# Filler matmuls between the stages of an attention and pooled-attention kernel, and row sums moved ahead of a projection's third term

**Profiler page.** The page is one execution under the profiler, slowest core; times in us unless marked ns, Lnnn a source line. Parts: engine busy times, 40 slices in busy tenths (PEclk is TensorE's granted clock), DMA queues, the critical chain, the costliest instruction groups (busy, mean ns, idle before and its releaser), DMA issues.

```text
span 2532.8 us, 62453 instructions
## 1 busy us (share of the span) xinstructions
PE 2454.7 (97%) x27054; PEld 782.1 (31%) x27054; DVE 2155.1 (85%) x1386; ACT 2262.0 (89%) x2510; POOL 456.6 (18%) x652
## 2 busy tenths in 40 slices
PE   8999999989999999999999999999899999999998
PEld 3222222242222222344442222222422222223443
DVE  6899999969999999796578999999799999997954
ACT  7999999979999999566589999999799999994663
POOL 0222222202222222110002222222022222220200
PEclk9999999999999999999999999999999999999999
DMA  3777777716777777201227777777177777771011
GB/s 113 148 147 143 147 147 144 147 44 136 145 148 144 147 147 143 57 1 69 85 67 147 146 145 146 149 143 145 40 145 145 148 144 146 148 143 24 1 59 42
DMA packets 94288, 296.13 MB, mean 117 GB/s; under 512 B 18640, under 2 KB 19728, under 8 KB 93744
## 3 DMA queue, kind: packets, MB, share of 16 engines
q0 software_dynamic: 73728, 268.47, 52.9%
q1 hardware_dynamic: 20288, 23.72, 2.9%
HBM read 14.75 MB, written 8.68 MB: 9 GB/s over the span
## 4 chain that ended last, share of the span: by engine, by line
ACT 62%; PE 22%; issue 7%; DVE 6%; DMA 3%; ACTq 0%; POOL 0%; DVEq 0%
ACT arena L505 40%; ACT arena L504 20%; PE psOL L835 7%; DVE arena L549 4%; PE scores L298 3%; DMA arena<-arena 3%; PE scores L734 2%; PE psOL L761 1%; PE scores L309 1%; PE scores L822 1%; PE scores L823 1%; PE scores L812 1%; PE scores L813 1%; PE scores L746 1%; PE psOL L724 1%
## 5 line engine op out<-in xcount | busy, mean ns | idle before, releaser
L549 DVE TENSOR_TENSOR arena<-arena 128x2048 f32<-128x2048 f32 x704 | 1613.4, 2292 | 98.9 <-ACT arena L505 39.6
L505 ACT ACTIVATE arena<-scores 128x1536 f32<-128x1536 f32 x1024 | 1547.4, 1511 | 0.0
L435 PE MATMUL psOL<-arena 128*32 128x512 f32 (+1 forms) x11264 | 1079.2, 484 | 2.9 <-ACT arena L505 1.4
L424 PE MATMUL psOL<-arena 32*128 32x512 f16 x3072 | 838.7, 379 | 14.7 <-ACT arena L504 13.5
L424 PE MATMUL scores<-arena 32*128 32x512 f16 x9216 | 845.7, 379 | 0.0
L504 ACT ACTIVATE arena<-psOL 128x512 f32<-128x512 f32 x1024 | 663.5, 648 | 1.5 <-PE scores L424 1.4
L575 POOL DMA_DIRECT2D arena<-arena x448 | 388.4, 890 | 1135.3 <-ACT arena L505 822.6
L424 PEld LDWEIGHTS psOL<-arena 32*128 32x128 f16 x3072 | 206.6, 92 | 829.5 <-ACT arena L504 704.6
L435 PEld LDWEIGHTS psOL<-arena 128*32 128x32 f32 x11264 | 268.0, 108 | 519.1 <-issue 431.5
L424 PEld LDWEIGHTS scores<-arena 32*128 32x128 f16 x9216 | 220.3, 92 | 0.0
L835 PE MATMUL psOL<-arena 128*128 128x512 f16 x768 | 170.3, 379 | 0.0
(11 more groups left out here) (116 smaller groups left out, 1418.1 us busy)
## 6 DMA issues: line engine op xcount, KB each, us to landing
arena<-arena POOLq DMA_DIRECT2D x512, 512.0 KB, 5.3
X<-in_x SPq DMA_DIRECT2D x16, 512.0 KB, 4.5
out<-arena SPq DMA_DIRECT2D x32, 256.0 KB, 2.0
arena<-pool_inv SPq DMA_DIRECT2D x2, 2048.0 KB, 8.0
arena<-in_w_qkv SPq DMA_DIRECT2D x1, 768.0 KB, 4.3
Ls<-L SPq DMA_DIRECT2D x32, 8.0 KB
att_inv<-Ls SPq DMA_DIRECT2D x32, 8.0 KB
arena<-in_W_w SPq DMA_DIRECT2D x2, 256.0 KB, 2.7
```

Of the source, the lines that this page charges most:

```text
L424: last = nc.tensor.matmul(dst[h], K[rows, kp, j * 128:(j + 1) * 128], Q[rows, qp, cs], start=(n == 0), stop=(n == 2))
L435: last = nc.tensor.matmul(both[h * D:(h + 1) * D, lo:hi], V[:, j, h * D:(h + 1) * D], P[:, r + h, lo:hi], start=(j == 0), stop=(j == JT - 1))
L505: nc.scalar.activation(P[:, r + 1:r + G, :], bank[n % 2].rearrange("p (u n) -> p u n", n=CH), ACT.Exp, scale=SCORE).then_inc(s_exp, 1)
L549: nc.vector.tensor_tensor(acc[:], old, P[:, r:r + G, :], ALU.add).then_inc(s_add, 1)
```

**Timings so far.**

| | us |
|---|---|
| median of 3 runs | 2533.55 |
| lowest and highest | 2532.65 and 2535.04 |
| the profiled execution's own time | 2534.94 |
| its span in the profile | 2532.8 |
| TensorE busy | 2454.7 (97%) |
| ScalarE busy | 2262.0 (89%) |
| VectorE busy | 2155.1 (85%) |
| mean granted TensorE clock | 0.990 |

**Task.**

```python
# layer 0: 8-head attention over 4096 positions, 2 batches, 256 channels
qkv = einsum('oc,bchw->bohw', w_qkv, x); q, k, v = split(qkv, 3, axis=1)
attn = softmax(einsum('bhdi,bhdj->bhij', q, k) / sqrt(d))          # d = 32
x = einsum('oc,bchw->bohw', w_proj, einsum('bhij,bhdj->bhdi', attn, v)) + x
# layer 1: attention on 2x2 max-pooled keys, one head
g_x, phi_x = maxpool2(conv1x1(x, g_w, g_b)), maxpool2(conv1x1(x[:, 64:], phi_w, phi_b))
theta_x = conv1x1(x[:, :64], theta_w, theta_b)
y = einsum('bnm,bmc->bnc', softmax(einsum('bnc,bcm->bnm', theta_x, phi_x)), g_x)
x = batchnorm(conv1x1(y, W_w, W_b)) + x
```

**Modification.** A helper `keep_busy(bank, times)` issues matmuls of weight columns into a PSUM bank whose contents are not read. It is called in four places of TensorE's program: ahead of a projection that follows an attention (4 matmuls), at the start of attention (7, and 3 behind the first scores), around the row sums at the start of the second layer (6 and 4), and ahead of the scores of its last stage, behind a wait on `s_free` (9). Besides, a projection calls the row sums of the attention before it ahead of the third term of its first unit, where they stood behind that unit.

```diff
+        def keep_busy(bank, times):
+
+            for _ in range(times):
+                nc.tensor.matmul(bank, wq[0][:, 0, 0:128], wq[0][:, 0, 0:CH], start=True, stop=True)
...
                     for n, (wp, xp) in enumerate(((0, Xh), (1, Xh), (0, Xl))):
                         if n == 0:
                             pe.wait_ge(s_xh, c + 1)
+                        if n == 2 and c == 0 and k == 0 and between:
+                            between(pe)
                         if n == 2:
                             pe.wait_ge(s_xl, c + 1)
...
+                if between:
+                    keep_busy(slot(5), 4)
                 for c in range(NC):
                     unit(c, 0)
-                    if c == 0 and between:
-                        between(pe)
                     unit(c, 1)
                     value_unit(c)
...
                 if free:
                     pe.wait_ge(*free)
+                keep_busy(both, 7)
                 pe.wait_ge(s_ev, NC - 1)
                 pe.wait_ge(s_ve, NC - 1)
                 scores(0, 0)
+                keep_busy(both, 3)
                 pe.wait_ge(s_ev, NC)
                 pe.wait_ge(s_ve, NC)
...
                 broadcast(0)
                 if between:
+                    keep_busy(slot(0), 6)
                     between(pe)
+                    keep_busy(slot(0), 4)
                 for c in range(NC):
...
+                pe.wait_ge(s_free, len(SIDES))
+                keep_busy(psL, 9)
                 pe.wait_ge(s_row, 16)
                 for k in range(2):
                     pe.wait_ge(s_e0, JT - 1 + k)
```

**After the run.** The kernel needs nearly the same time, 0.45% less.

| | before | changed |
|---|---|---|
| median, us | 2532.91 (6 runs) | 2521.94 (6 runs) |
| lowest and highest, us | 2531.12 and 2535.04 | 2520.43 and 2523.02 |
| the profiled execution's own time, us | 2534.94 | 2522.21 |
| its span, us | 2532.8 | 2520.5 |
| mean granted TensorE clock | 0.990 | 0.997 |

The changed kernel is faster by 11 us; the ratio is 0.9955, 95% interval 0.9944 to 0.9966. The forecast was 2518.5 us with a range of 2512 to 2527 us: inside the range, with the gain overestimated by over a third (15 us forecast against 11).

The account below looks back on a forecast made before the run. TensorE was taken to limit the projection and the start of the second layer, its granted clock falling when it idles between stages. Terms: 7 + 4.6 + 3 - 1.2 + 1.7 = 15.1 us, so 2518.5 us; range 2512 to 2527 us.

Parts of the forecast that it names:

- The projections: Entry to each batch's second projection: moved row sums hide in TensorE's wait, clock held; 3.5 us per batch, 7 in all.
- The start of the second layer: Six matmuls fill the 1.38 us gap; about 4.6 us gained in the first batch, 3 us in the second.
- The start of attention: Seven matmuls add 1.5 us ahead of the first scores, against 0.6 us of slack; net loss 1.2 us.
- the last stage: At its entry nine matmuls fit a 2.1 us gap; six score matmuls get back 0.85 us per batch, 1.7 us.

**Why the prediction came out where it did.**

Gains by place are read here by comparing the start of one and the same ScalarE activation in the traces of two kernels, and "the first profiles" are those taken of the kernel before and of the changed kernel when the change was timed. A fall is a stretch at the low level of the granted clock (0.50, 1.2 GHz).

**The main cause of the gain** is the move of the row sums. At the two projections that follow an attention TensorE waits for the low half of the input; the row sums moved into this wait, ahead of the third term, and leave the chain. With this move alone and no filler, the kernel took 2522.43 us against 2535.24 us (ratio 0.9950) and, timed again, 2524.08 against 2535.34 us (0.9957); the whole change has 0.9955. With all fillers and no move it was 0.9979. In five profiles with the move ScalarE's schedule comes forward by 3.3 us on average at each projection, in the six without it the schedule is 0.6 us late, both against the first profile of before: 3.9 us each, 7.8 us in the kernel. At full clock the two row sums take 1.07 us each, so about 2.1 us of each place is work taken off the chain and the rest, some 1.7 us, the clock (an estimate from these durations). It fell at one of ten such entries with the move and at all twelve without, and at the one where it fell with the move 2.2 us were gained. The four fillers ahead of the projection add nothing that shows: 3.60 and 3.31 us came forward with them, 3.60 and 3.30 us in the second profile of the move alone.

**The projections, 7 us forecast: right in mechanism, near in size.** In the first profiles it was 6.9 us. The row sums of 1.17 and 1.71 us on the chain are the right rows for it, but part of the clock's share is in them already, as one eight took 1.71 us where it takes 1.07 us at full clock.

**The start of the second layer, 4.6 and 3 us forecast: right mechanism, but the term that was most off; its price was read from one execution with two long falls.** The first profiles give 4.5 and 3.9 us. In the kernel with only these fillers the clock fell at neither start, and the ratio was 0.9970. With fillers 16 columns wide it fell at both, and the first start gained 0.00 us. Over all profiles it fell at all twelve such starts without full-width fillers and at one of ten with them, so the mechanism is shown. But the first profile of before had falls of 10.2 us at both starts. In five more profiles without full-width fillers there, at least one of the two starts had a shorter or cheaper fall. On average over six such profiles and five with the fillers, these bring 3.5 and 1.5 us, 5.0 in all against 7.6 forecast. The forecast also left it open whether the clock would fall at the second start, since a gap ahead of the first broadcast stays; it did not fall there in four of five profiles.

**The start of attention, a net loss of 1.2 us forecast: right in sign, too small.** Seven fillers of 1.51 us delayed the first exponential by 1.1 us at the two entries of the second batch, where 0.9 us was forecast, and the clock falls that they avoid are cheap, as ScalarE is the limit there: without them, but with the rest of the change, the clock fell at three of four entries, for 13.7 us in all, and all four entries together lost 0.33 us. Three profiles with them lose 1.74 us on average over all four entries, and eight without gain 0.07 us: 1.8 us. Taken out of the changed kernel, they left it at ratio 0.9939; that interval (0.9922 to 0.9955) overlaps that of the whole change, so the direction is shown by the profiles and not by the times.

**The step that failed: the last stage.** The forecast said that nine matmuls fit into the gap of 2.1 us and that six score matmuls get back 0.85 us per batch, 1.7 us in all. They do fit, and these score matmuls ran at full clock. But 4 us later TensorE waits 1.99 us for ScalarE's exponentials, and there the clock fell in three of four last stages of the changed kernel's two profiles. The chain of waits and TensorE's timeline of the first one:

```profile
1149.22 1.44 ACT O L949
1150.66 0.14 issue
1150.80 0.49 PE scores L833
1151.29 0.43 PE scores L834
```

```profile
1150.80 0.49 PE L833 MATMUL scores<-arena 128*128 128x512 f16 x1 [1.99 <-ACT O L949]
```

The gain was 0.4 us in the first profiles. On average over eight last stages with the fillers it is 0.76 us, against 0.20 us over fourteen without: 1.1 us in the kernel. So the step that failed is that the clock would stay up behind the fillers: the gap behind the filled one had not been looked at. Over all profiles the clock fell in three of eight last stages with these fillers and in 13 of 14 without; with them a stage gained 1.0 us on average where the clock held, which is near the 0.85 us forecast, and 0.3 us where it fell. A matmul of 512 columns starts here 0.43 us after the one before, and 0.22 us at full clock. For this distance the Trainium skill, "TensorE: Matmul & The Clock Gate", section "Wait — 56ns, not 53.3ns?", gives 426.7 and 215.7 ns, and the trace agrees.

**The sum.** The averages add up to 7.8 + 5.0 - 1.8 + 1.1 = 12.1 us, against 11.0 us between the medians and 15.1 us forecast. Most of the 3 us too many are the starts of the second layer (2.6 us) priced by a profile with two long falls. What stays open: by these averages the move alone should bring 7.8 us, the fillers alone 4.3 us; measured are 12.8 and 11.3 us, and 5.3 us. Chance in where the clock fell is a poor account of the excess of the move. The first timing's interval (0.9934 to 0.9967, 8.4 to 16.7 us) leaves 7.8 us out, the second's (0.9943 to 0.9970, 7.6 to 14.5 us) just holds it, and each of the nine timed executions was 10.8 us or more below the median of the kernel before. Their mean granted clock was 0.992 to 0.995, 0.9933 on average, against 0.989 to 0.991, 0.9901 on average, in 25 of the kernel before. By an estimate from these two means that is 16 us less at the low level, of which the projections account for about 7 us in the profiles. So the move went along with fewer or shorter falls in stages that it doesn't touch as well. Why was not settled, and the fillers then bring less on top of the move than the ledger by place gives them.

**Falls differ between executions of one program.** With the move alone, the fall at the first start of the second layer lasted 3.4 us in one profile and 10.2 us in the other. The Trainium skill, "TensorE: Matmul & The Clock Gate", section "What's actually happening", says that what watches TensorE's activity runs freely and isn't reset when a kernel starts. These two profiles agree with that, as far as two executions can.

**What to carry to other kernels.**

First take work off the chain by moving real work into the wait; here that brought as much as the whole change, and the clock then stayed up in nine of ten such places. Fill a gap with matmuls that do nothing only where TensorE itself is the limit behind the gap; where another engine is, they cost their overrun of the slack and give little back, and the next gap has to be looked at too. Before pricing a clock fall, take two or three profiles of the same kernel: one shows one draw.

**What the runs showed of the hardware beyond expectation.**

- How long the low level lasted at one and the same place differed by execution: 3.4 or 6.8 us at the first projection behind attention, 3.4 or 10.2 us at a start of the second layer.
- TensorE stayed at 0.50 though it was busy without a gap: at 1036 to 1040 us of the second profile of the move alone, 4.00 of 4 us were busy in fp32 matmuls (of the broadcast and of the projection) at 0.50.
- Short waits came before a fall: at the first start of the second layer of the kernel before, 0.35 and 1.38 us of idle time within 5 us, with matmuls and a broadcast from 4 partitions between them; the clock fell 1.5 us after the second wait ended.
- Three profiles of the kernel before placed their falls differently and had the same 44.4 us at the low level (its last stretch, at the kernel's end, left out) and ends within 1.2 us.
